# Three edits to a four-layer vision-transformer kernel: output residual moved by DMA, running sums ahead of the queries, last norm applied per token

## The chip, the cores and the metric

The kernel is one launch on one core of a Trainium2 chip. The core has TensorE (PE, matrix products; its weight loads are listed as PEld), VectorE (DVE), ScalarE (ACT), GpSimd (POOL), SyncE (SP, which here only issues DMA transfers) and 16 DMA engines. The metric is the device time of one execution in microseconds. Everything is float32, or float32 split into a high and a low part where a product has to be exact.

## The reference, cut to what matters

Sixteen images of 38 tokens (two class tokens and 36 patches) with 256 features pass through an embedding and four layers, each added to the stream `h`.

```python
h = tokens(x)                                              # (16, 38, 256)
h = h + L0_attn(layernorm(h))   # q, k = silu(x Wq), silu(x Wk); decay from a running sum of log_alpha
h = h + L0_ffn(layernorm(h))    # attention whose values and outputs go through chosen experts
h = h + L1_attn(layernorm(h))   # attention over the 16 images at one position
h = h + L1_ffn(layernorm(h))    # expert choice
return h

def layernorm(x, eps=1e-05):
    m = mean(x, -1); v = var(x, -1)
    return (x - m) / sqrt(v + eps)

# L0_attn, the part of the running sums
log_alpha = -softplus(x @ Wa + ba)          # (b, s, 16 heads)
cum = cumsum(log_alpha, axis=1)             # along the 38 tokens of an image
decay = exp(where(causal, cum_i - cum_j, -inf))
attn = (q @ k.T) * decay

# L1_ffn: 8 experts, 9 tokens of each image for each expert
probs = softmax(x @ choice_w.T)             # (b, s, 8)
G, I = top_k(swap(probs), k=9)
x_in = x[I]                                 # (b, 8, 9, 256)
out = zeros; out[I] += G * (silu(x_in @ w1) @ w2)
```

## The kernel before, in words

All work is laid out by hand on five instruction streams, one block for each engine, with semaphores between them. Nothing is reordered by a planner: the order in the code is the order on each engine, and the order of the PSUM tiles is a list that `psum_order` writes out by hand.

`h` is kept transposed: features on 128 partitions, two chunks of 128 (`KC`), and 608 columns, one for each token of the 16 images (38 each). Halves of 304 columns (8 images) are the unit of most steps; where tokens have to be on partitions there are six groups of 114 or 76 tokens (`GRP`). PSUM has eight banks: four in a ring (`ring`), which most tiles take in turn (a tile waits until the tile four places before it was read), and four accumulators (`acc`, also called `four`).

**First layer.** After the norm, PE makes a small product for log_alpha (`la`, L769), then the values of four head pairs (six tiles `v0`, L741 to L743, three products for each exact one), and then for each of eight head pairs `c`: queries `q0`, keys `k0`, the decay, scores, the gate `g0`. In the first of the eight (`c == 0`) the running sums stand between keys and decay: products with a triangular matrix (`cum_t`, L838, and `cum`, L842). ACT raises the decay to exponentials (L1430), twelve instructions for each `c`, and the scores (L870) need a bank that those exponentials free.

**Last layer.** The third layer ends with the product of L1150, and DVE adds it to `h` in four pieces (L2104), two for each half. Then `norm(3)` runs over features: PE averages `h` and its squares over the partitions (L697 to L710), ACT takes squares, logarithm and exponential, DVE makes the normed `hn` (L1686). From `hn` PE makes the routing logits (`route`, L1178, 64 columns of weights of which 8 are real) and the tokens with tokens on partitions (`x_tok`, L1186, transposes). DVE and ACT take the softmax over eight experts (L2110 to L2131), PE transposes the probabilities (L1197), DVE finds the nine largest (L2140 to L2152), PE brings the ranks back (L1206 to L1211), DVE makes the selection (`pick`, L2158). PE gathers (L1223), makes the scattering matrix (L1233), and then runs eight experts: hidden layer (`hid`, L1247) and output (`y`, L1258), in the order hid 0, hid 1, y 0, hid 2, y 1, ..., hid 7, y 6, y 7. At the end it transposes (L1267) and scatters (L1276) into the four accumulators, DVE copies those (L2180) to `res`, and four transfers write `out`.

The residual of the output is in those accumulators before anything is scattered: `residual(k)` transposes `h` into bank `k` by 8 products with the identity (L1165; the trace has two records for each product of float32). The four calls stand in PE's order at places where it had been waiting: two before `route`, one after the last `x_tok`, one before the last rank product.

The expert weights come in 16 transfers of 512 KB, two for each expert: transfer `m` holds the first matrix of expert `m // 2` if `m` is even and the second if it is odd. Six slots hold them, so SP issues transfer 6 and later ones (L645) only when the last product that read the slot's content is done: hid (m - 6) / 2 for an even `m`, y (m - 6) // 2 for an odd one. SP works through its list strictly in order.

## Time and profile before

| | |
|---|---|
| median of 3 runs | 419.09 us |
| lowest and highest | 417.63 and 420.25 us |
| the profiled execution | 416.32 us |
| its span in the profile | 414.5 us |
| PE busy | 387.0 us (93%) |
| DVE busy | 284.7 us (69%) |
| ACT busy | 194.5 us (47%) |
| POOL busy | 83.7 us (20%) |
| mean granted clock of TensorE, share of full speed | 0.995 |

The profile is that of one execution. All positions are microseconds from the start of its span, and the execution's own time is 1.8 us longer than the span. Busy shares are means over stages that differ much; what an edit is worth is read at its place, from the chain of waits and the order of time there. The granted clock has two levels in this trace, 1.00 (2.4 GHz) and 0.50 (1.2 GHz).

### The profile page before, as it was taken

How to read it: one execution, taken by the hardware profiler on the slowest of the kernel's cores; microseconds unless marked ns; L12 is line 12 of the kernel's file. 1: busy time of each engine (PE TensorE's matmuls, PEld its weight loads, DVE VectorE, ACT ScalarE, POOL GpSimd, SP SyncE). 2: the span in 40 equal slices, each digit the busy share in tenths (PEclk: the TensorE clock that was granted, in tenths of full speed). 3: DMA queues.
4: the chain of work that ended last, by engine and by line, in shares of the span. 5: the costliest groups of instructions: out<-in, count | busy, mean ns of one | idle time of the engine just before them, and what ended most of it. 6: DMA issues, size and time to landing. Idle time of an engine off the chain costs nothing.

```text
span 414.5 us, 8834 instructions
## 1 busy us (share of the span) xinstructions
PE 387.0 (93%) x3511; PEld 336.2 (81%) x3511; DVE 284.7 (69%) x567; ACT 194.5 (47%) x450; POOL 83.7 (20%) x58
## 2 busy tenths in 40 slices
PE   8899998999999789999999999999799979899996
PEld 5677887888888458898998999999795866799983
DVE  0586367947877987778994998799798688640112
ACT  1587576537677437761344254225405545322123
POOL 0344054516564422320000002000000050020000
PEclk9999899999999999999999999999999999999999
DMA  8726110100101010694441365266100000007812
GB/s 294 304 94 203 69 52 0 52 2 26 53 17 62 1 51 2 181 258 146 134 132 58 111 195 140 83 150 247 51 2 0 3 5 2 2 2 206 261 43 101
DMA packets 15400, 39.30 MB, mean 95 GB/s; under 512 B 2744, under 2 KB 3768, under 8 KB 15232
## 3 DMA queue, kind: packets, MB, share of 16 engines
q1 hardware_dynamic: 13776, 37.51, 28.9%
q10 hardware_dynamic: 1584, 1.23, 0.9%
q8 instruction: 28, 0.46, 0.4%
q14 instruction: 12, 0.10, 0.1%
HBM read 37.53 MB, written 1.20 MB: 93 GB/s over the span
## 4 chain that ended last, share of the span: by engine, by line
PE 73%; DVE 11%; ACT 5%; issue 3%; DMA 3%; POOL 2%; SPq 2%; DVEq 0%; ACTq 0%
PE ring L741 10%; PE ring L742 8%; PE ring L743 8%; PE acc L741 5%; PE acc L742 5%; PE acc L743 5%; PE ring L1247 4%; PE ring L1258 4%; PE ring L731 3%; SPq L607 2%; PE ring L870 2%; PE acc L676 2%; PE ring L799 2%; DMA raw<-in_pieces 2%; ACT region_x L1430 2%
## 5 line engine op out<-in xcount | busy, mean ns | idle before, releaser
L741 PE MATMUL ring<-hn_hi,w_hi 128*128 128x304 f32 x256 | 82.4, 322 | 2.5 <-POOL w_lo L2207 1.5
L742 PE MATMUL ring<-hn_lo,w_hi 128*128 128x304 f32 x256 | 77.6, 303 | 0.0
L743 PE MATMUL ring<-hn_hi,w_lo 128*128 128x304 f32 x256 | 77.2, 302 | 0.0
L741 PEld LDWEIGHTS ring<-hn_hi,w_hi 128*128 128x128 f32 x256 | 48.4, 189 | 7.5 <-POOL w_lo L2207 1.9
L741 PE MATMUL acc<-act_hl,w_hi 128*128 128x304 f32 x160 | 49.4, 309 | 4.2 <-POOL act_hl L2240 2.4
L742 PEld LDWEIGHTS ring<-hn_lo,w_hi 128*128 128x128 f32 x256 | 48.4, 189 | 0.1
L743 PEld LDWEIGHTS ring<-hn_hi,w_lo 128*128 128x128 f32 x256 | 48.5, 189 | 0.0
L742 PE MATMUL acc<-act_hl,w_hi 128*128 128x304 f32 x160 | 48.3, 302 | 0.0
L743 PE MATMUL acc<-act_hl,w_lo 128*128 128x304 f32 x160 | 48.1, 301 | 0.0
L2207 POOL TENSOR_TENSOR w_lo<-raw,w_hi 128x1024 fp32r<-128x1024 f32 (+1 forms) x16 | 36.9, 2317 | 45.2 <-ACT w_hi L1357 45.1
L1973 DVE TENSOR_TENSOR act_hl<-region_x 128x1216 fp32r<-128x1216 f32 x32 | 44.8, 1420 | 0.3
L741 PEld LDWEIGHTS acc<-act_hl,w_hi 128*128 128x128 f32 x160 | 30.1, 188 | 6.5 <-issue 5.2
L1357 ACT ACTIVATE w_hi<-raw 128x1024 fp32r<-128x1024 f32 (+1 forms) x30 | 29.8, 1006 | 5.6 <-DMA raw<-in_pieces 5.5
L742 PEld LDWEIGHTS acc<-act_hl,w_hi 128*128 128x128 f32 x160 | 30.1, 188 | 0.0
L743 PEld LDWEIGHTS acc<-act_hl,w_lo 128*128 128x128 f32 x160 | 30.1, 188 | 0.0
L1790 DVE SCALAR_TENSOR_TENSOR region_x<-region_x,ring 128x304 f32<-128x304 f32 x32 | 14.8, 470 | 19.1 <-ACT region_x L1398 19.0
L1944 DVE COPY_PREDICATED region_x<-region_x,ring 128x304 f32<-128x304 int32 x56 | 25.0, 495 | 2.6 <-PE ring L743 2.6
L1495 ACT ACTIVATE region_x<-region_x 114x456 f32<-114x456 f32 (+1 forms) x16 | 7.2, 452 | 40.3 <-DVE region_x L1915 40.3
L2176 DVE COPY region_x<-ring 128x288 f32<-128x288 f32 x8 | 3.7, 458 | 29.7 <-PE ring L1258 29.7
L1430 ACT ACTIVATE region_x<-ring,region_x 114x114 f32<-114x114 f32 (+1 forms) x96 | 23.1, 372 | 1.1 <-DVE region_x L1800 1.1
L2232 POOL TENSOR_TENSOR region_x<-region_x,minus_half 128x16 f32<-128x16 f32 x6 | 20.4, 3408 | 8.9 <-DVE region_x L1768 8.9
L1508 ACT ACTIVATE region_x<-region_x 114x114 f32<-114x114 f32 (+1 forms) x48 | 14.7, 369 | 14.1 <-DVE region_x L1926 13.9
(292 smaller groups left out, 774.2 us busy)
## 6 DMA issues: line engine op xcount, KB each, us to landing
raw<-in_pieces SPq DMA_DIRECT2D x26, 512.0 KB, 4.1
region_x<-onehot_rows SPq DMA_DIRECT2D x56, 152.0 KB, 3.9
region_x<-in_mlp SPq DMA_DIRECT2D x9, 512.0 KB, 4.8
raw<-in_mlp SPq DMA_DIRECT2D x7, 512.0 KB, 4.1
region_x<-in_patches SPq DMA_DIRECT2D x6, 288.0 KB, 5.4
csb<-in_csb SPq DMA_DIRECT2D x1, 1514.0 KB, 13.5
raw<-in_pieces SPq DMA_DIRECT2D x4, 256.0 KB, 3.1
out<-region_x SPq DMA_DIRECT2D x4, 256.0 KB, 2.0
```

Source lines behind the costliest of these rows:

```text
L741: mm(out, w[0][cols_w], x[0][cols_x], start=start, stop=False)
L742: mm(out, w[0][cols_w], x[1][cols_x], start=False, stop=False)
L743: return mm(out, w[1][cols_w], x[0][cols_x], start=False, stop=stop)
L1247: last = mm(p[:, i * n:(i + 1) * n], w_mlp[m % 6][:, at:at + 128], x_in[:, kc, e], start=(kc == 0), stop=(kc == KC - 1))
L1258: last = mm(p[:, mc * n:(mc + 1) * n], w_mlp[m % 6][:, at:at + 128], hid[(e - 1) % 2][:, f * n:(f + 1) * n], start=(f == 0), stop=(f == 3))
L1357: A(w_hi[:, n % SPLIT, 0:width], raw[:, n % RAW, 0:width], ACT.Copy).then_inc(hi_done, 1)
L1430: last = A(decay[i][0:r, x * r:(x + 1) * r], bank("decay", c, i)[0:r, x * r:(x + 1) * r], ACT.Exp, bias=cum[0:r, gi, hd:hd + 1])
L1790: V.scalar_tensor_tensor(dst[:, hf * HT:(hf + 1) * HT], tanh_qk[i], 1.0, bank(name, c, hf)[:, 0:HT], ALU.add, ALU.mult).then_inc(dve_evac, 1)
L1944: V.copy_predicated(vt[:, half], chosen[j % MASKS][:, half].bitcast(I32), data).then_inc(dve_evac, 1)
L1973: V.tensor_tensor(act_hl[:, :, o:o + T], gout_hl, chosen[i % MASKS].unsqueeze(1).to_broadcast([128, 2, T]), ALU.mult).then_inc(masked, 1)
L2207: G.tensor_tensor(w_lo[:, n % SPLIT, 0:width], raw[:, n % RAW, 0:width], w_hi[:, n % SPLIT, 0:width].bitcast(F32), ALU.subtract).then_inc( ...
L2232: G.tensor_tensor(gstd[l % 2], gvar[l % 2], minus_half[:, :], ALU.pow).then_inc(gstd_done, 1)
```

## The change

Three edits, with what they need around them.

1. **Residual by transfers.** The four `residual` calls go. ACT, having made `x_tok`, copies the same transposed tokens (of `h` itself now) to a second buffer `h_rows`, six copies. After the weight transfer `m == 10`, SP waits for these and issues 16 transfers, one for each image, 38 rows of 256 elements each, from `h_rows` to the rows of `res`. The scatter products start their banks afresh, and DVE's last four copies become additions to `res`. ACT (before `y_tok`, which shares memory with `h_rows`) and DVE (before the additions) wait for all 16.
2. **Running sums ahead of queries.** `cum_t` and `cum` move ahead of `q0` in `c == 0`, on PE, ACT and DVE alike. The weights of `la` are padded from 16 to 80 columns, and five small DVE instructions that prepare constants move to an earlier place.
3. **Last norm by tokens.** `norm(3)` goes. The logits are products of `h` itself with weights from which the mean over features was taken off (done once, in the second layer, with a product and a subtraction), and a ninth column gives each token's mean. A second set of products of the same size gives the mean of squares (`meansq3`), with tokens on partitions. DVE and ACT turn both into one scale and one offset for each token on tiny tiles, and ACT applies them when it copies `x_tok` out of PSUM, six copies instead of three. POOL has no part in it any more. PE is given 4 and 6 products into a spare bank in two places where it would wait (`keep_busy`).

```diff
@@ psum_order
             if c % 4 == 0:
                 for gi in range(6):
                     add("dve", "v0", c // 4, gi)
+            if c == 0:
+                for hf in halves:
+                    add("dve", "cum_t", hf)
+                add("dve", "cum")
             for hf in halves:
                 add("dve", "q0", c, hf)
...
-    norm(3)
     add("dve", "route")
+    add("dve", "meansq3")
...
@@ block.sync
                 sp.dma_start(w_mlp[m % 6], io["mlp"][:, m * PIECE:(m + 1) * PIECE]).then_inc(mlp_loaded[m % 6], 16)
+                if m == 10:
+                    sp.wait_ge(rows_copied, 6)
+                    for g, (t0, r) in enumerate(GRP):
+                        for i in range(r // S):
+                            b = t0 // S + i
+                            k, p, t = b // 4, b // 2 % 2, b % 2
+                            sp.dma_start(res[64 * t:64 * t + S, k, D * p:D * p + D],
+                                         h_rows[S * i:S * i + S, g, :]).then_inc(rows_moved, 16)
@@ block.tensor
                     if c == 1 and e == 5:
                         pe.wait_ge(dora_sq, 4)
                         p = open_tile("fro")
+                        pe.wait_ge(loaded["choice"], 16)
+                        for kc in range(KC):
+                            mm(p[:, 16:16 + E3], mean_set[:, :], choice3[:, kc, 0:E3], start=(kc == 0), stop=(kc == KC - 1))
...
-            norm(3)
-            residual(0)
-            residual(1)
...
+            for hf in range(2):
+                pe.wait_ge(out2_added, 2 * hf + 2)
+                for gi in BY_HALF[3 * hf:3 * hf + 3]:
+                    t0, n = GRP[gi]
                     for kc in range(KC):
+                        last = mm(route[0:n, gi * RC:(gi + 1) * RC], h[:, kc, t0:t0 + n], choice3[:, kc, :],
+                                  start=(kc == 0), stop=(kc == KC - 1))
             last.then_inc(tiles_filled, 1)
+            for hf in range(2):
+                pe.wait_ge(squared, 6 + hf + 1)
+                for gi in BY_HALF[3 * hf:3 * hf + 3]:
+                    t0, n = GRP[gi]
+                    for kc in range(KC):
+                        last = mm(meansq[0:n, gi * RC:(gi + 1) * RC], sq[:, hf, kc, t0 - hf * HT:t0 - hf * HT + n],
+                                  mean_set[:, 0:RC], start=(kc == 0), stop=(kc == KC - 1))
+            last.then_inc(tiles_filled, 1)
...
-            tokens_of(0)
-            tokens_of(1)
+            for g2 in range(3):
+                tokens_of(g2)
+            keep_busy(4, four[3])
             p = open_tile("probs_t")
...
-            tokens_of(2)
+            keep_busy(FILL3, four[3])
             p = open_tile("rank_t")
-            residual(2)
...
-            residual(3)
             pe.wait_ge(rank_done, 1)
...
-                              y_tok[0:72, b, :], start=False, stop=True, skip_group_check=True)
+                              y_tok[0:72, b, :], start=True, stop=True)
@@ block.scalar
-            norm(3)
+            nc.scalar.preload_act_table_set("natural_log_exp_and_others")
+            for hf in range(2):
+                act.wait_ge(out2_added, 2 * hf + 2)
+                act.wait_ge(tiles_filled, filled("meansq", 2, hf))
+                A(sq[:, hf], h[:, :, hf * HT:(hf + 1) * HT], ACT.Square).then_inc(squared, 1)
+            act.wait_ge(var_done, 7)
+            A(rstd3[0:GMAX], var3[0:GMAX], ACT.Ln).then_inc(act_step, 1)
+            stepped[0] += 1
+            act.wait_ge(act_step, stepped[0])
+            A(rstd3[0:GMAX], rstd3[0:GMAX], ACT.Exp, scale=-0.5).then_inc(rstd_done, 1)
...
+            for g in range(6):
+                r = GRP[g][1]
+                act.wait_ge(tiles_filled, filled("x_tok", g // 2))
+                last = A(x_tok[0:r, g, :], bank("x_tok", g // 2)[0:r, D * (g % 2):D * (g % 2) + D], ACT.Identity,
+                         bias=offset3[0:r, g:g + 1], scale=rstd3[0:r, g:g + 1])
+                if g % 2:
+                    last.then_inc(act_evac, 1)
+            for g in range(6):
+                r = GRP[g][1]
+                A(h_rows[0:r, g, :], bank("x_tok", g // 2)[0:r, D * (g % 2):D * (g % 2) + D],
+                  ACT.Copy).then_inc(rows_copied, 1)
...
+            act.wait_ge(rows_moved, 16 * B)
             for b2 in range(8):
@@ block.vector
+            for r, a, b in both:
+                last = V.tensor_tensor(offset3[0:r, a:b], mean3[0:r, a:b], mean3[0:r, a:b], ALU.mult)
+            settle(last)
+            dve.wait_ge(tiles_filled, filled("meansq3"))
+            for r, a, b in both:
+                last = V.tensor_tensor(var3[0:r, a:b], by_group(bank("meansq3")[0:r], a, b)[:, :, 0],
+                                       offset3[0:r, a:b], ALU.subtract)
+            last.then_inc(dve_evac, 1)
+            dve.wait_ge(dve_evac, evacuated("meansq3"))
+            V.tensor_scalar(var3[0:GMAX], var3[0:GMAX], 0.0, EPS, ALU.max, ALU.add).then_inc(var_done, 1)
+            dve.wait_ge(rstd_done, 7)
+            for r, a, b in both:
+                last = V.tensor_tensor(pwork[0:r, a:b, :], pwork[0:r, a:b, :],
+                                       rstd3[0:r, a:b].unsqueeze(2).to_broadcast([r, b - a, E3]), ALU.mult)
+            last.then_inc(shifted3, 1)
...
+            dve.wait_ge(rows_moved, 16 * B)
             for k in range(4):
                 dve.wait_ge(res_filled, k + 1)
-                V.tensor_copy(res[:, k, :], four[k][:, :]).then_inc(res_done, 1)
+                V.tensor_tensor(res[:, k, :], four[k][:, :], res[:, k, :], ALU.add).then_inc(res_done, 1)
```

How the order of the streams moves is shown at three places; the line numbers of the changed kernel differ by some ten to twenty. A bracket names the semaphores that an instruction waits for.

PE in the first layer, before: the last products of `v0` and the first of the queries, and then the end of the keys, the running sums (L838, L842) and the decay (L860).

```order
L743 MATMUL ring<-w_hi,hn_lo 76x512
L741 MATMUL ring<-hn_hi,w_hi 128x304 [waits dve_evac,lo_done]
...
L743 MATMUL ring<-hn_hi,w_lo 128x304
L838 MATMUL ring<-cst,region_x 64x114 [waits dve_evac,la_done]
L838 MATMUL ring<-cst,region_x 64x76
L842 MATMUL ring<-region_x,cst 114x16 [waits dve_evac]
L842 MATMUL ring<-region_x,cst 76x16 x2
L860 MATMUL ring<-cum_t,act_hl 128x456 [waits dve_evac,sel_set]
```

PE in the first layer, changed: the same places (L757 to L759 are the three products, L845 and L849 the sums, L876 the decay, L886 the scores).

```order
L759 MATMUL ring<-w_hi,hn_lo 76x512
L845 MATMUL ring<-cst,region_x 64x114 [waits dve_evac,la_done]
L845 MATMUL ring<-cst,region_x 64x76
L849 MATMUL ring<-region_x,cst 114x16 [waits dve_evac]
L849 MATMUL ring<-region_x,cst 76x16 x2
L757 MATMUL ring<-hn_hi,w_hi 128x304 [waits dve_evac,lo_done]
...
L876 MATMUL ring<-cum_t,act_hl 128x456 [waits dve_evac,sel_set]
L886 MATMUL ring<-region_x 114x114 [waits act_evac,dve_evac]
```

The sums went from between keys and decay to between values and queries; the scores still wait for ACT's exponentials.

PE in the last layer, changed: from the last product of the third layer to the rank product (L1183 `route`, L1191 `meansq3`, L1200 `x_tok`, L692 the products into the spare bank, L1212 `probs_t`, L1220 to L1224 `rank_t`).

```order
L1169 MATMUL acc<-region_x,small_w 128x304 x3
L1183 MATMUL ring<-small_w,h 114x64 [waits dve_evac,out2_added]
L1183 MATMUL ring<-small_w,h 114x64 [waits out2_added]
L1191 MATMUL ring<-mean,region_x 114x64 [waits squared]
L1200 MATMUL acc<-cst,h 114x128 x8
L1200 MATMUL acc<-cst,h 76x128 x4
L692 MATMUL acc<-csb 128x512 x4
L1212 MATMUL ring<-cst,region_x 32x38 [waits spread_done,dve_evac]
L692 MATMUL acc<-csb 128x512 x6
L1220 MATMUL ring<-cst,region_x 114x128 [waits dve_evac]
L1224 MATMUL ring<-cst,region_x 114x128 [waits rank_done]
```

Between the third layer and the logits nothing is left but the wait for `h`; the 32 residual products are gone.

SP at the end of the program, changed: the weight transfers (L653) and the residual's (L660).

```order
L653 DMA region_x<-in_mlp 128x1024 [waits tiles_filled] x3
L653 DMA raw<-in_mlp 128x1024 [waits tiles_filled] x2
L660 DMA region_x<-region_x 38x256 [waits rows_copied]
L660 DMA region_x<-region_x 38x256 x15
L653 DMA raw<-in_mlp 128x1024 [waits tiles_filled]
L653 DMA region_x<-in_mlp 128x1024 [waits tiles_filled] x3
L653 DMA raw<-in_mlp 128x1024 [waits tiles_filled]
L664 DMA out<-region_x 128x512 [waits res_done] x4
```

Transfers 11 to 15 of the weights now stand behind the 16 small ones; before, nothing stood between transfers 10 and 11.

## Rows read from the trace of the kernel before

**Rows 1.** The page: span, and the chain that ended last by engine.

```profile
span 414.5 us, 8834 instructions
PE 73%; DVE 11%; ACT 5%; issue 3%; DMA 3%; POOL 2%; SPq 2%; DVEq 0%; ACTq 0%
```

**Rows 2.** Stretches: from:to, length, busy time (instructions) of each engine, PEclk, DMA share, GB/s.

```profile
41.00:42.00 1.00, 0.24 (x4) 0.27 (x6) 0.00 (x0) 1.00 (x6) 0.00 (x0) 0.96 1.09 389
42.00:43.00 1.00, 1.00 (x14) 1.00 (x14) 0.00 (x0) 1.00 (x6) 0.00 (x0) 0.50 0.98 396
45.00:46.00 1.00, 1.00 (x12) 0.65 (x11) 0.00 (x0) 0.42 (x1) 0.00 (x0) 0.83 0.00 0
52.00:53.00 1.00, 0.25 (x2) 0.10 (x1) 0.89 (x2) 1.00 (x6) 0.00 (x0) 1.00 0.00 0
```

**Rows 3.** Chain that ended last, first layer: start, length, engine, tile, line.

```profile
37.73 1.19 PE ring L838 x12
41.76 1.77 PE ring L870 x16
45.34 0.44 PE ring L870 x8
53.21 1.06 PE ring L870 x16
55.30 0.43 PE ring L870 x8
```

**Rows 4.** Order of time, VectorE: the last step of log_alpha (start, busy; idle before).

```profile
32.23 0.56 DVE L1755 SCALAR_TENSOR_TENSOR region_x<-region_x 114x64 f32<-114x64 f32 x4 [0.31 <-ACT region_x L1388]
```

**Rows 5.** The chain that ended last, last layer up to the rank product.

```profile
352.52 1.90 PE acc L1165 x32
354.42 2.30 PE ring L1178 x24
357.05 0.28 DVE region_x L2114 x2
357.34 0.34 ACT region_x L1620 x2
361.69 1.02 PE acc L1165 x16
362.71 0.42 PE ring L1211 x2
```

**Rows 6.** Order of time, last layer: start, busy, engine, line, operation; brackets: idle before.

```profile
346.93 2.67 DVE L2104 SCALAR_TENSOR_TENSOR h<-acc,vec,h 128x304 f32<-128x304 f32 x4 [0.87 <-PE acc L1150]
356.54 1.04 PE L1186 MATMUL ring<-cst,hn 128*114 128x128 f32 x8
357.58 1.06 ACT L1625 ACTIVATE region_x<-ring 114x512 f32<-114x512 f32 x2
361.76 0.28 DVE L2152 TENSOR_TENSOR region_x<-region_x 128x114 f32<-128x114 f32 x1
364.06 4.15 PE L1223 MATMUL ring<-region_x 114*128 114x216 f32 x24 [0.29 <-DVE region_x L2158]
```

**Rows 7.** Order of time on SP: weight transfers 9 and 10, and 12.

```profile
380.17 0.80 SPq L645 DMA_DIRECT2D raw<-in_mlp  x2
384.46 0.43 SPq L645 DMA_DIRECT2D region_x<-in_mlp  x1
```

**Rows 8.** DMA issues (KB each, median us to landing); the mask transfers' issue times, ns.

```profile
region_x<-in_mlp SPq DMA_DIRECT2D x9, 512.0 KB, 4.8
L607 SPq DMA_DIRECT2D region_x<-onehot_rows x56: 444/596/1368, 169.7 to 276.2; - x56
```

**Rows 9.** DMA queues: packets, MB, time of packets as share of 16 engines' span.

```profile
q1 hardware_dynamic: 13776, 37.51, 28.9%
q10 hardware_dynamic: 1584, 1.23, 0.9%
```

**Rows 10.** Chain that ended last, at the start of hid 6.

```profile
391.90 1.96 PE ring L1247 x16
```

More of the change, by code:

```diff
@@ L218 @@
 IN_ACC.update({("v2", g): g for g in range(3)})
+IN_ACC.update({("x_tok", g): g for g in range(3)})
 RING_TILES = [t for t in PSUM_TILES if t[0] not in IN_ACC]
@@ L429, in build @@
         rest8, rest9, taken, slot = (cut(S) for _ in range(4))
-        cut(S * S - 24 - 4 * S)
+        mean3, var3, rstd3, offset3 = (cut(6) for _ in range(4))
+        cut(S * S - 24 - 4 * S - 24)
         assert cut.at <= NX
@@ L540, in build @@
         res_done = sem("res_done")
+        rows_copied = sem("rows_copied")
+        rows_moved = sem("rows_moved")
         def filled(*name):
@@ L820, in _ @@
                             last.then_inc(tiles_filled, 1)
+                    if c == 0:
+                        pe.wait_ge(la_done, 1)
+                        upto = const("neg_upto")
+                        for hf in range(2):
+                            p = open_tile("cum_t", hf)
+                            for gi, (t0, r) in enumerate(GRP):
+                                if t0 // HT == hf:
+                                    o = t0 - hf * HT
+                                    last = mm(p[0:64, o:o + r], la_twice[0:r, gi, :], upto[0:r, 0:r], start=True, stop=True)
+                            last.then_inc(tiles_filled, 1)
+                        p = open_tile("cum")
+                        for gi, (_, r) in enumerate(GRP):
+                            last = mm(p[0:r, gi * 16:gi * 16 + 16], upto[0:r, 0:r], la_twice[0:r, gi, 0:16],
+                                      start=True, stop=True)
+                        last.then_inc(tiles_filled, 1)
                     w = piece("qkgo", c)
@@ L1213, in _ @@
             first = open_tile("gather", 0)
-            keep_busy(3, first)
             pe.wait_ge(act_evac, evacuated("x_tok", 2))
@@ L1400, in _ @@
             for c in range(C0):
+                if c == 0:
+                    for hf in range(2):
+                        act.wait_ge(tiles_filled, filled("cum_t", hf))
+                        A(cum_t[0:64, hf * HT:(hf + 1) * HT], bank("cum_t", hf)[0:64, 0:HT],
+                          ACT.Copy).then_inc(cum_hi_done, 1)
                 if c < C0:
@@ L1417, in _ @@
                     if c == 0:
-                        for hf in range(2):
-                            act.wait_ge(tiles_filled, filled("cum_t", hf))
-                            A(cum_t[0:64, hf * HT:(hf + 1) * HT], bank("cum_t", hf)[0:64, 0:HT],
-                              ACT.Copy).then_inc(cum_hi_done, 1)
                         act.wait_ge(dve_evac, evacuated("cum"))
@@ L1621, in _ @@
             last.then_inc(exp3_done, 1)
-            for g2 in range(3):
-                r = GRP[2 * g2][1]
-                act.wait_ge(tiles_filled, filled("x_tok", g2))
-                A(x_tok[0:r, 2 * g2:2 * g2 + 2, :], bank("x_tok", g2)[0:r, :].rearrange("p (g n) -> p g n", g=2),
-                  ACT.Copy).then_inc(act_evac, 1)
+            act.wait_ge(offset3_done, 1)
+            for g in range(6):
[9 more added lines that the diff above has]
+                  ACT.Copy).then_inc(rows_copied, 1)
             A(scatter_t[0:72, T:T + PAD], h_all[0:72, KC * T:], ACT.Copy)
@@ L1802, in _ @@
                     last.then_inc(dve_evac, 1)
+                if c < C0:
+                    if c == 4:
+                        v_tiles(1)
+                    for i in range(4):
+                        name, hf = ("q0", "k0")[i // 2], i % 2
+                        dst = (q0, k0)[i // 2][c % 2]
+                        dve.wait_ge(tanh_done, 4 * c + i + 1)
+                        V.scalar_tensor_tensor(dst[:, hf * HT:(hf + 1) * HT], tanh_qk[i], 1.0,
+                                               bank(name, c, hf)[:, 0:HT], ALU.add, ALU.mult).then_inc(dve_evac, 1)
                 if c >= 2:
@@ new lines, in _ @@
+            last.then_inc(dve_evac, 1)
+            dve.wait_ge(dve_evac, evacuated("meansq3"))
+            V.tensor_scalar(var3[0:GMAX], var3[0:GMAX], 0.0, EPS, ALU.max, ALU.add).then_inc(var_done, 1)
+            dve.wait_ge(rstd_done, 7)
+            for r, a, b in both:
+                last = V.tensor_tensor(pwork[0:r, a:b, :], pwork[0:r, a:b, :],
+                                       rstd3[0:r, a:b].unsqueeze(2).to_broadcast([r, b - a, E3]), ALU.mult)
+            last.then_inc(shifted3, 1)
@@ L2117, in _ @@
+            for r, a, b in both:
+                last = V.scalar_tensor_tensor(offset3[0:r, a:b], mean3[0:r, a:b], -1.0, rstd3[0:r, a:b],
+                                              ALU.mult, ALU.mult)
+            last.then_inc(offset3_done, 1)
             dve.wait_ge(exp3_done, 1)
```

97 lines of the change are left out of this document (33 added, 64 removed).

## The prediction, made before the changed kernel was run

> **What bounds the kernel now.** I read the page first: PE has 73% of the chain that ended last and DVE 11% [rows 1], so what leaves PE's stream, or lets PE start earlier, counts in full, and work on ACT, POOL or DMA counts only where PE waits for it. Then, as the edits touch three places, I read the chain, the order of time and the stretches at each.
>
> First layer, 41 to 46: PE is busy 0.24 of the microsecond from 41, runs at clock 0.50 from 42, and is at 1.00 again late in the one from 45 [rows 2]. Before it fell, PE had made the thin products of the running sums (from 37.73) [rows 3] and then waited for ACT's exponentials.
>
> Last layer, 347 to 364: the chain goes once through PE, DVE and ACT. `h` is complete at 346.93 + 2.67 = 349.60 [rows 6]; after the norm come 1.90 us of residual products and 2.30 of logits; ACT's softmax exponential starts at 357.34; and the last residual call (361.69, 1.02 us) holds up the rank product at 362.71 [rows 5], for which DVE had been ready at 361.76 + 0.28 = 362.04 [rows 6].
>
> Experts, 370 to 402: PE has no gap. Weight transfer 10 is issued by 380.17 + 0.80 = 380.97 and transfer 12 at 384.46 [rows 7]; a transfer lands 4.8 us after its issue [rows 8]; hid 6, the reader of transfer 12, starts at 391.90 [rows 10]. So this transfer has 391.90 - (384.46 + 4.8) = 2.6 us to spare, and it is needed before transfer 11, as y 5 follows hid 6.
>
> **The change, part by part** (positions are those of before; gains upstream move both sides alike).
>
> *Running sums ahead of queries.* No product is added. The stall for the exponentials stays: ACT must still take the keys' tanh before them. What goes is the clock's fall. From the first scores to the second part PE took 45.34 - 41.76 = 3.58 us; the same work for the next head pair took 55.30 - 53.21 = 2.09 [rows 3], and there PE had idled just as long (0.25 busy) with dense queries and keys before it, and the clock stayed at 1.00 [rows 2]. In the new order dense products stand on both sides of the sums. Gain 1.5 us; bounds 0 (it falls all the same) and 1.7 (half of the 3.4 us or so at 0.50 [rows 2]). A wait is added ahead of the queries, for log_alpha; DVE has it at 32.23 + 0.56 = 32.79 [rows 4], and PE asks for it about 24 products before 37.73, some 3.5 us, so near 34.2: it costs nothing, and cover is 1.4 us. The small DVE steps moved are early work that nothing waits for, at 0. The wider weights of `la` (80 columns): the 64-column logits take 2.30/24 = 0.096 us a record [rows 5], so at worst 0.024 each, 0.6 in all, if time went by columns; I take 0, as the weight loads of 114 columns stay. Their 64 KB more take 0.16 us of DMA at 396 GB/s for 0.98 of the engines [rows 2], behind the first inputs: 0.
>
> *Weights without their mean.* Two products of 8 columns (4 records) in a stage that PE bounds, at 0.1 each, as the logits [rows 5]: 0.4. DVE gets three tiny steps there, up to 0.3 more. I take +0.5; bounds 0.3 and 0.8.
>
> *Norm by tokens and no residual, up to the softmax.* The logits' second half may start when `h` is complete at 349.60; 12 records at 0.096 end at 350.8. The squares' products, 24 records of the same form, end at 353.1; ACT's square of the second half, now without a wait for PE's mean, fits before its use. Then five small steps follow in turn: subtract, clamp, logarithm, exponential, multiply, at 0.27 each (nearest: 0.28 for a pair of DVE steps and 0.34 for a pair of ACT steps [rows 5]): 1.35. ACT's softmax exponential then starts near 354.45 instead of 357.34: gain 2.9, bounds 2.4 (0.37 a step) and 3.3. Its continuation to the spread probabilities is unchanged. Beside it PE makes 12 transposes at 0.13 (1.04/8 [rows 6]) and the 4 spare products, done by about 355.7, before the probabilities come near 356.3.
>
> *Residual out of the ranks.* The rank product can start 0.13 after DVE's 362.04, not at 362.71: gain 0.5, bounds 0.3 and 0.6. The 6 spare products stand in the DVE chain of 2.4 us, and end before it.
>
> *ACT's twelve copies* at no more than 0.53 each (1.06/2 for twice the columns [rows 6]): the six for `x_tok` end by 354.8 + 3.2 = 358.0, ahead of the gather (364.06 - 3.4 = 360.7), the six for the residual by 361.2, long before SP asks. 0. If the cover went, each would cost 0.3 to 0.5. DVE's last additions read the same 512 columns as the copies did: 0.
>
> So far 1.5 + 2.9 + 0.5 - 0.5 = 4.4 us gained, bounds 1.9 and 5.3.
>
> *The 16 transfers.* They are issued behind transfer 10, and transfers 11 to 15 stand behind them on SP and in the same queue. No transfer of before has a number of rows that 16 or 8 doesn't divide; these have 38. The packets' price: q1's average is 139 ns (0.289 x 16 x 414.5 us / 13776) for 2.7 KB, q10's 38 ns for 0.78 KB [rows 9]; on the line through both a row of 1 KB takes 51 ns; by the full rate of 396 GB/s / (16 x 0.98) [rows 2] it takes 41. I take 46. The whole is 608 rows. Bounds: shared by all 16 engines, 38 x 46 ns = 1.75 us; in equal shares of whole rows, 38 goes only on two engines (or one), and 304 x 46 ns = 14.0 us on each of the two. I take two engines: with 128, 64 and 8 rows equal shares is what every transfer so far could have had, and nothing in the rows speaks for unequal ones; it is the least certain step here.
>
> The Trainium skill's page "DMA: Bandwidth & Descriptors", section "Why a DMA increments its semaphore by 16 and not by 1", says that a transfer uses the largest number of engines up to 16 that divides the slowest dimension, and always the lowest-numbered ones; by it, these use the same two. No row here shows it, and it speaks against this change.
>
> With two engines: these have transfer 10's share until about 384, then 14.0 us of small rows to 398, then transfers 11 and 12, each 512 KB at 404 GB/s = 1.3 us. Transfer 12 is there near 400.7 instead of 389; hid 6 starts 8.8 us late. Bounds of this stall: 6.5 (41 ns a row, started 1 us sooner) and 10.5. Transfers 13 to 15 then come 1.3 us after one another, sooner than the 1.96 us that PE takes for a matrix [rows 10], so no second stall. PE idles almost 9 us there and the clock will have fallen; one low stretch as in the first layer costs about 1.7; bounds 0 and 3.4 (two such). ACT and DVE wait for the rows only at 402 and later, when they have landed.
>
> Sum: -4.4 + 8.8 + 1.7 = +6.1 us on the profiled execution's 416.3 (span 414.5 and 1.8 around it): 422.4. That execution was 2.8 below the median of 419.1, so the median comes to **425.2 us**. This case's own range is 421.5 to 428.5. Over 1% is 4.2 us.
>
> **The rivals.**
> - *Shared by all engines, SP late.* The rows need 2 us; only the issue counts: 16 at 0.40 (two in 0.80 [rows 7]) to 0.60 us (the masks' [rows 8]) take 6.4 to 9.6 from 380.97, two more issues bring transfer 12's to 387.8 to 391.0, and it lands at 392.6 to 395.8: a stall of 0.7 to 3.9, say 2. Time 419.1 - 4.4 + 2 = 416.7, not slower. For it: sixteen engines serve all large transfers. It decides against my forecast from about eight engines on.
> - *Everything hidden.* As this, but issues of 0.33 or less and quick landings: 419.1 - 4.4 = 414.7, faster by 1%.
> - *One engine, or the issue blocked by a full queue* behind 304 rows: 28 us of rows; stall 22: about 438. Against it: equal shares allow two engines.
> - *The clock falls again* in the first layer, or in the thinner last one, within the forecast: +1.5, 426.7.
>
> **How the numbers follow.** Two engines: 0.62 (0.50 of it over 423.3, 0.12 within 1%). Shared, SP late: 0.19, all within 1%. Hidden: 0.15, faster. One engine or a blocked queue: 0.04. Slower 0.54, same 0.31, faster 0.15. The range reaches from 415.0 to 428.5: about 0.55 of the first case, the second, and a part of the third near its edge make 0.8.
>
> **What would show it.** First layer: clock 1.00 from 40 to 46 and scores spaced by 2.1 us. Last layer: 3.4 us less between the third layer's last addition to `h` and the first gather. Experts: a gap of PE before hid 6 that a DMA of the weights ends, a low clock behind it, and the DMA share low (two engines of 16, 0.13) for some 14 us. It would be wrong if the DMA share were high and short there, if PE had no gap before hid 6, or if the small rows took much less than 41 ns each.

## The result, and the profile after

| | before | changed |
|---|---|---|
| median of 5 runs each, us | 419.09 | 426.95 |
| lowest and highest | 416.36 and 421.13 | 423.91 and 427.80 |
| the profiled execution (before: not one of the five) | 416.32 | 423.91 |
| its span | 414.5 | 421.6 |
| mean granted clock | 0.995 | 0.988 |

The changed kernel is slower by 1.8%: ratio 1.018, 95% interval 1.012 to 1.024. Between the medians lie 7.9 us, between the profiled executions 7.6; 6.1 had been forecast.

The page of the changed kernel: the span, busy times of the engines, the chain that ended last by engine, and the clock in 40 slices of the span.

```profile
span 421.6 us, 8774 instructions
PE 383.7 (91%) x3470; PEld 334.3 (79%) x3470; DVE 281.4 (67%) x572; ACT 195.5 (46%) x455; POOL 82.5 (20%) x57
PE 73%; DVE 11%; ACT 4%; SPq 3%; issue 3%; POOL 2%; DMA 2%; DVEq 0%; ACTq 0%
PEclk9999999999999999999999999999999999999599
```

PE and POOL do less than before, and the span is 7.1 us longer. Compared with [rows 1], SPq (the issue of transfers on SP) has risen from 2% to 3% of the chain, and the one slice with a low clock lies near 396. The waits of PE (line waited at, who released it: us in total, times, longest) name the place.

```profile
PE ring L1259 <- DMA region_x<-in_mlp: 11.3, 1, 11.3
PE ring L886 <- ACT region_x L1444: 2.9, 3, 1.0
```

L1259 is the hidden layer of an expert. There is one wait of 11.3 us for a DMA; the next in total is that for the exponentials, 2.9 us in three waits of at most 1.0. The chain through that stall (start, length, engine, line), with 16 rows of L660, the row transfers, of which the first, the slowest and the last are shown:

```profile
375.11 0.71 SPq L660
...
381.73 1.13 SPq L660
...
386.47 0.58 SPq L660
387.09 1.10 SPq L653
388.24 9.01 DMA region_x<-in_mlp
397.29 4.08 PE ring L1259 x16
401.38 1.96 PE ring L1270 x16
```

SP works through the 16 row transfers from 375.11 to 387.05 (11.94 us), then issues weight transfer 11 and, at 388.24, weight transfer 12. This lands 9.0 us later, at 397.25, and hid 6 starts. It runs for 4.08 us instead of the 1.96 of [rows 10]. The stretches (from:to, length, busy times, PEclk, DMA share, GB/s) show what the DMA engines did meanwhile:

```profile
374.00:376.00 2.00, 2.00 (x18) 2.00 (x18) 0.46 (x1) 0.41 (x1) 0.00 (x0) 1.00 0.78 203
382.00:384.00 2.00, 2.00 (x19) 2.00 (x18) 0.46 (x1) 0.41 (x1) 0.00 (x0) 1.00 0.16 51
386.00:388.00 2.00, 0.00 (x0) 0.00 (x0) 0.46 (x1) 0.00 (x0) 0.00 (x0) 1.00 0.13 43
388.00:390.00 2.00, 0.00 (x0) 0.00 (x0) 0.00 (x0) 0.00 (x0) 0.00 (x0) 1.00 0.68 132
392.00:394.00 2.00, 0.00 (x0) 0.00 (x0) 0.00 (x0) 0.00 (x0) 0.00 (x0) 0.50 1.04 326
398.00:400.00 2.00, 2.00 (x10) 2.00 (x10) 0.00 (x0) 0.32 (x1) 0.00 (x0) 0.50 0.13 53
402.00:404.00 2.00, 2.00 (x18) 2.00 (x18) 0.46 (x1) 0.00 (x0) 0.00 (x0) 1.00 0.00 0
```

A share of 0.13 is 2 engines of 16. The small rows' own packets last from 379.2 to 394.1, 15.0 us without a break, at a median of 49 ns for each KB. The weights that SP has issued from 387.09 on begin to move at 388.8, on the engines that carry no rows (0.68), and from 390 on the share is near 1.00; on the two with the rows they come last. So transfer 12, issued at 388.24, is complete only 3.1 us after the last row. PE idles, the clock is at 0.50 from before 392 until after 400, and is 1.00 again at 402.

Ahead of the experts the edits did gain. In the first layer (chain, then one stretch):

```profile
33.56 1.19 PE ring L845 x12
40.95 1.06 PE ring L886 x16
43.04 0.43 PE ring L886 x8
41.00:42.00 1.00, 1.00 (x17) 0.89 (x17) 0.00 (x0) 1.00 (x6) 0.00 (x0) 1.00 1.03 412
```

The running sums stand at 33.56, 4.2 us sooner than the 37.73 of [rows 3]. The two parts of the scores are 2.09 apart instead of 3.58, with the clock at 1.00. In the last layer (order of time):

```profile
344.46 2.68 DVE L2138 SCALAR_TENSOR_TENSOR h<-acc,vec,h 128x304 f32<-128x304 f32 x4 [0.87 <-PE acc L1169]
357.25 1.42 DVE L2214 TENSOR_TENSOR region_x<-ring,cst 114x576 f32<-114x576 f32 x2 [0.57 <-PE ring L1224]
358.15 4.15 PE L1235 MATMUL ring<-region_x 114*128 114x216 f32 x24 [0.94 <-DVE region_x L2214]
```

`h` is complete at 344.46 + 2.68 = 347.14 and the gather starts at 358.15: 11.01 us, where before it was 364.06 - 349.60 = 14.46 [rows 6]. That is 3.45 less, for 3.4 forecast.

The account of the profiled executions: the gather starts 5.9 us sooner (364.06 against 358.15). The stall adds 11.3, the low clock behind it 4.08 - 1.96 = 2.1. Together -5.9 + 11.3 + 2.1 = +7.5, and DVE's last step, which ends the kernel's work, starts at 418.49 instead of 410.97: +7.5. What follows that step inside the span is 0.4 us shorter than before, and what an execution takes outside its span is 2.3 us instead of 1.8; the kernel before and e6_sums_only show 1.8 to 1.9 there in every execution, the kernels with the norm by tokens 2.2 to 2.4. No run shows why.

### The profile page after: what moved, and what is told of

Same layout as the page of the kernel before. It is cut to its first block, busy times and chain, and to the rows that moved or that the text cites. A ratio compares the mean times of both kernels' runs of the same rounds, so it can differ in the third digit from the quotient of the medians.

```text
span 421.6 us, 8774 instructions
## 1 busy us (share of the span) xinstructions
PE 383.7 (91%) x3470; PEld 334.3 (79%) x3470; DVE 281.4 (67%) x572; ACT 195.5 (46%) x455; POOL 82.5 (20%) x57
## 4 chain that ended last, share of the span: by engine, by line
PE 73%; DVE 11%; ACT 4%; SPq 3%; issue 3%; POOL 2%; DMA 2%; DVEq 0%; ACTq 0%
PE ring L757 11%; PE ring L758 9%; PE ring L759 9%; PE acc L757 5%; PE acc L758 5%; PE acc L759 5%; PE ring L1259 3%; PE ring L747 3%; SPq L660 3%; PE ring L1270 2%; DMA region_x<-in_mlp 2%; PE ring L886 2%; PE acc L692 2%; PE ring L815 2%; ACT region_x L1444 2%
## 5 line engine op out<-in xcount | busy, mean ns | idle before, releaser
L757 PE MATMUL ring<-hn_hi,w_hi 128*128 128x304 f32 x256 | 82.0, 320 | 2.0 <-POOL w_lo L2264 1.6
L759 PE MATMUL ring<-hn_hi,w_lo 128*128 128x304 f32 x256 | 76.9, 300 | 0.0
L757 PEld LDWEIGHTS ring<-hn_hi,w_hi 128*128 128x128 f32 x256 | 48.2, 188 | 6.7 <-POOL w_lo L2264 1.9
L757 PE MATMUL acc<-act_hl,w_hi 128*128 128x304 f32 x160 | 49.4, 309 | 4.2 <-POOL act_hl L2297 2.4
L759 PEld LDWEIGHTS ring<-hn_hi,w_lo 128*128 128x128 f32 x256 | 48.1, 188 | 0.0
L759 PE MATMUL acc<-act_hl,w_lo 128*128 128x304 f32 x160 | 48.1, 301 | 0.0
L757 PEld LDWEIGHTS acc<-act_hl,w_hi 128*128 128x128 f32 x160 | 30.1, 188 | 6.3 <-issue 5.0
L759 PEld LDWEIGHTS acc<-act_hl,w_lo 128*128 128x128 f32 x160 | 30.1, 188 | 0.0
L1259 PE MATMUL ring<-region_x 128*128 128x144 f32 x96 | 14.6, 312 | 11.3 <-DMA region_x<-in_mlp 11.3
L1259 PEld LDWEIGHTS ring<-region_x 128*128 128x128 f32 x96 | 13.9, 212 | 11.5 <-DMA region_x<-in_mlp 11.5
```

What stands on the lines that cost most here:

```text
L757: mm(out, w[0][cols_w], x[0][cols_x], start=start, stop=False)
L759: return mm(out, w[1][cols_w], x[0][cols_x], start=False, stop=stop)
L1259: last = mm(p[:, i * n:(i + 1) * n], w_mlp[m % 6][:, at:at + 128], x_in[:, kc, e], start=(kc == 0), stop=(kc == KC - 1))
```

## The experiments

Three questions stood open. Is it the number of DMA engines that carry the rows, SP's issue of sixteen transfers, or both, that holds up the weights? Are the other edits worth what the trace of one execution says? And is the order of the running sums worth anything in the time, as it is in that trace? Each experiment starts from the changed kernel unless it says otherwise, and each ratio is to runs of the kernel before on the same chip (medians there 417.6 to 418.1 us).

**e1_no_rows: without the row transfers.**

```diff
-                if m == 10:
-                    sp.wait_ge(rows_copied, 6)
...
-            act.wait_ge(rows_moved, 16 * B)
-            dve.wait_ge(rows_moved, 16 * B)
```

> The changed kernel without its 16 residual transfers and without the two waits for them (its output lacks the residual). If the transfers alone cause the gap of 11.3 us before hid 6 and the low clock behind it (2.1 us), the gap is gone and the span falls from 421.6 to about 408.2, 1.5% below the kernel before; PE's chain up to the first gather stays at 358.2. If something else in the last layer is slow (the additions at the end, the six more copies of ACT), a part of the 7 us of loss stays and the span is above 410.

Measured: median 414.0 us, ratio 0.989 (0.984 to 0.995), and no wait of PE for a DMA among the experts. All that the change loses is thus lost through the row transfers and the waits for them: 1.018 against 0.989 is 12 us. The profiled execution had a span of 412.9, longer than expected, since its clock fell in three other places; the page's line of it shows them:

```profile
PEclk9999999999999999999999999999899998989999
```

At a mean clock of 1.00 one run had a span of 409.2, and the two of before at 1.00 412.8 and 413.6. The other edits are worth 3.6 us by the medians (417.6 against 414.0). The sum of the prediction had 4.4, but of other terms: 3.45 of it are seen in the last layer, and the 1.5 for the running sums are not found in the median by the last two experiments.

**e2_48_rows: 26% more bytes, on more engines.** The ten rows more carry nothing that is read.

```diff
-                            sp.dma_start(res[64 * t:64 * t + S, k, D * p:D * p + D],
-                                         h_rows[S * i:S * i + S, g, :]).then_inc(rows_moved, 16)
+                            sp.dma_start(res[64 * t:64 * t + 48, k, D * p:D * p + D],
+                                         h_rows[S * i:S * i + 48, g, :]).then_inc(rows_moved, 16)
```

> The changed kernel with transfers of 48 rows instead of 38 (the ten more rows are read and written where nothing is used), at the same place. Two causes are to be told apart. (a) Two engines carry everything: with 48 rows, which 16 divides, the rows spread over 16 engines, the DMA share in the stretch rises from 0.14 to 0.3 or more, and the small packets end with their issue. (b) SP's issue itself, 16 in 11.9 us: if that stays at 0.75 us each, weight transfer 12 is still issued near 388.2 and lands near 393, a gap of PE of about 7 us instead of 11.3, span near 417. If the slow issue came from the two full queues, the issues fall to 0.4 to 0.6, and the gap to 1 to 4 us, span 409 to 413. If 38 rows were not the reason for the low share, nothing changes: gap 11, span 421.

Measured: 420.4 us, ratio 1.008 (1.005 to 1.012). Waits, and SP in order of time:

```profile
PE ring L1259 <- DMA region_x<-in_mlp: 5.9, 1, 5.9
379.24 11.21 SPq L660 DMA_DIRECT2D region_x<-region_x  x16
383.00:384.00 1.00, 1.00 (x11) 1.00 (x10) 0.00 (x0) 0.41 (x1) 0.00 (x0) 1.00 0.84 268
386.00:388.00 2.00, 2.00 (x19) 2.00 (x17) 0.46 (x1) 0.41 (x1) 0.00 (x0) 1.00 0.30 80
```

In the last of these rows the small rows move alone: a share of 0.30 is more than four engines' worth, though SP feeds them no faster than before. In the one above it they have just come free behind the weights, and 249 rows of 46 ns end in one microsecond, or 12 us of packets' time, which takes more than ten engines. With 26% more bytes the stall is halved. The DMA is no longer what holds up the weights, as its packets are done in 8.7 us; what is left is SP, which needs 11.21 us for sixteen issues and puts transfer 12 out at 391.12. It lands 4.85 us later, as a weight transfer did before the change (4.8). SP's issue is thus a second limit, close behind the first; in the changed kernel it is hidden, as the rows there outlast it.

**e3_short_rows: 38 rows, a quarter of the bytes.** Three quarters of the residual are missing in its output.

```diff
-                            sp.dma_start(res[64 * t:64 * t + S, k, D * p:D * p + D],
-                                         h_rows[S * i:S * i + S, g, :]).then_inc(rows_moved, 16)
+                            sp.dma_start(res[64 * t:64 * t + S, k, D * p:D * p + 64],
+                                         h_rows[S * i:S * i + S, g, 0:64]).then_inc(rows_moved, 16)
```

> The changed kernel with 16 transfers of 38 rows of 64 elements instead of 256 (three quarters of the residual are left out). The number of rows and so of engines and of packets stays; a packet should take 20 ns or less instead of 49. If SP's issue is slow by itself, it stays at 11.9 us for 16, transfer 12 is issued near 388 and the gap is about 7 us; if it is slow because two queues are full, it falls to below 0.6 each and the gap to 1 to 4 us.

Measured: 419.95 us, ratio 1.004 (1.001 to 1.008).

```profile
PE ring L1259 <- DMA region_x<-in_mlp: 4.4, 1, 4.4
379.60 9.94 SPq L660 DMA_DIRECT2D region_x<-region_x  x16
384.00:386.00 2.00, 2.00 (x18) 2.00 (x18) 0.00 (x0) 0.54 (x2) 0.00 (x0) 1.00 0.16 27
```

Its packets take 18 ns each, so that two engines (share 0.16) keep up with SP. The 4.4 us that are left come from the issue alone: 9.94 / 16 = 0.62 us each with the pause behind it. That is the lower of the two issue times expected, and still the stall is a little above the 1 to 4 us expected with it. The stall of the change splits into these 4.4 and 11.3 - 4.4 = 6.9 us that the two engines' work adds, by its own length and by slowing some of SP's issues (11.94 us for the sixteen instead of 9.94).

**e9_37_rows: one row less in each transfer.**

```diff
-                            sp.dma_start(res[64 * t:64 * t + S, k, D * p:D * p + D],
-                                         h_rows[S * i:S * i + S, g, :]).then_inc(rows_moved, 16)
+                            sp.dma_start(res[64 * t:64 * t + 37, k, D * p:D * p + D],
+                                         h_rows[S * i:S * i + 37, g, :]).then_inc(rows_moved, 16)
```

> The changed kernel with transfers of 37 rows instead of 38, so that the last row of each image doesn't get its residual (the output is wrong there). Nothing else differs, and there is less to move. If a transfer of whole rows is shared out in equal parts, 37 goes on one engine alone: 592 rows at the 49 ns that a row of 1 KB took here are 29 us on it. SP's last issue of them would end later still if the queue fills up, the weights behind them could not be complete before some 379 + 29 + 3 = 411, and the PE gap before hid 6 would be 22 to 28 us instead of 11.3, with a DMA share near 0.06 in it. The rival, that the issue on SP alone holds up the weights (11.9 us of it), gives the same 11 us gap and the same 0.13 to 0.16 share as 38 rows. If rows are shared out unequally the gap is below 11.

Measured, in one run: 440.5 us. Wait, one stretch, SP in order of time, and the chain:

```profile
PE ring L1259 <- DMA region_x<-in_mlp: 24.4, 1, 24.4
396.00:398.00 2.00, 0.00 (x0) 0.00 (x0) 0.00 (x0) 0.00 (x0) 0.00 (x0) 0.50 0.07 22
377.62 24.51 SPq L660 DMA_DIRECT2D region_x<-region_x  x16
403.98 8.85 DMA region_x<-in_mlp
```

This is the plainest of the experiments: 3% less to move makes the kernel some 13 us slower, and the gap is longer by as much. The share is 0.07, one engine of 16, and the gap is 24.4 us. SP's issues take 1.3 to 2.2 us each from the fifth on, where most took 0.6. Their mean with the pause, 1.78 us, is the time of one transfer's rows on one engine (37 at 49 ns, 1.8 us): SP waits for the rows in the queue. Whole rows in equal shares is what the DMA does here: 38 on two engines, 37 on one. The prediction's rival "one engine, or the issue blocked by a full queue" is what this kernel does; its price there, 438 us, is near what was measured.

The Trainium skill's page "DMA: Bandwidth & Descriptors", section "Why a DMA increments its semaphore by 16 and not by 1", has this as a rule (the largest number of engines up to 16 that divides the slowest dimension on both sides of the transfer). The traces of 37 and 38 rows agree with it, at shares of 0.07 and 0.13 in their gaps, and that of 48 rows doesn't contradict it, with more than ten engines.

**e4_48_spread: 48 rows, four transfers behind each of weight transfers 8, 10, 12 and 14.**

```diff
-                if m == 10:
+                if m in (8, 10, 12, 14):
                     sp.wait_ge(rows_copied, 6)
-                    for g, (t0, r) in enumerate(GRP):
-                        for i in range(r // S):
+                    images_at = [(g, i) for g, (_, r) in enumerate(GRP) for i in range(r // S)]
+                    for g, i in images_at[2 * m - 16:2 * m - 12]:
```

> Transfers of 48 rows, and four behind each of the weight transfers 8, 10, 12 and 14 instead of 16 behind transfer 10. Four issues take 1.6 to 3.0 us, SP has about 3.1 us between one pair of weight transfers and the next, and the rows spread over all engines: every weight transfer is issued within 0.5 us of when its slot comes free, PE has no gap, the clock stays at 1.00 through the experts, span near 408.3 (as without transfers), ratio to the kernel before about 0.985. If small transfers cost PE in another way (packets that hold up the weights), a gap of 0.5 to 2 us is left before some expert.

Measured: 413.9 us, ratio 0.990 (0.985 to 0.994), no wait for weights. Four issues take 2.4 to 3.1 us, which fit between two weight transfers. The gain is smaller than the 1.5% expected, which was worked out for a clock of 1.00 throughout; the profiled execution had three falls of it outside the experts, and a span of 413.2. It does all that the changed kernel does, and is faster than both kernels.

**e5_38_spread: the same order with 38 rows.** The edit is that of e4_48_spread, with `S` rows.

> The transfers of 38 rows again, but four behind each of the weight transfers 8, 10, 12 and 14, so that SP is never late. What is left is the queue of the two engines alone. Four transfers give each of the two engines 76 rows at 49 ns = 3.7 us, and two weight transfers 2.5 us more, against 3.9 us between pairs: a backlog that grows by 2.3 us a pair. If two engines carry the small rows, a gap of PE of 1 to 4 us in all comes before hid 6, hid 7 or y 7, and it is a DMA that ends it; if SP's issue was the whole cause of the gap in the changed kernel, there is none, as with 48 rows.

Measured: 419.1 us, ratio 1.005 (1.001 to 1.009).

```profile
PE ring L1259 <- DMA region_x<-in_mlp: 4.4, 2, 2.2
381.72 4.22 SPq L660 DMA_DIRECT2D region_x<-region_x  x4
390.40 2.23 PE L1259 MATMUL ring<-region_x 128*128 128x144 f32 x16 [2.21 <-DMA region_x<-in_mlp]
```

The two kernels differ by ten rows in 48 that nobody reads, and by 5 to 6 us (ratio 1.005 against 0.990). So two engines with rows in the weights' queue, without the block of sixteen issues, cost 4.4 us before two hidden layers (and 0.8 in two smaller waits). That SP would never be late, as expected, did not hold: the last two sets of four issues took 4.2 and 4.0 us where 48 rows took 2.4 and 3.1, so a part of the 4.4 may come through SP, whose issues lengthen while rows wait. With its two gaps of 2.2 us the clock stayed at 1.00, and the products behind them took 2.23 us, as undisturbed ones do in this view, where one gap of 4.4 (e3_short_rows) was followed by a hidden layer of 4.21.

**e8_from_act: 38 rows, issued by ScalarE,** two transfers behind each expert's hidden layer.

```diff
@@ block.sync
-                if m == 10:
-                    sp.wait_ge(rows_copied, 6)
...
@@ block.scalar
+                act.wait_ge(rows_copied, 6)
+                images_at = [(g, i) for g, (_, r) in enumerate(GRP) for i in range(r // S)]
+                for g, i in images_at[2 * e:2 * e + 2]:
...
+                    act.dma_start(res[64 * t:64 * t + S, k, D * p:D * p + D],
+                                  h_rows[S * i:S * i + S, g, :]).then_inc(rows_moved, 16)
```

> The transfers of 38 rows issued from ScalarE, two behind each expert's hidden layer, so that SP's list holds weights alone. The two engines carry the same 15 us of small rows, but from another queue. If the gap came because the weights stood behind the rows in one queue (and behind their issue on SP), there is no gap or one below 1 us: margin of a weight transfer 2.6 us, its share on the two engines slowed at most to half (1.3 us more). If the load of the two engines alone is what matters, a gap of 2 us or more stays. The DMA share between weight transfers should again be near 0.13 at times.

Measured: 413.0 us, ratio 0.990 (0.985 to 0.995), no wait for weights. A stretch with weights and rows together, one behind the last weights, and a pair of issues:

```profile
386.00:388.00 2.00, 2.00 (x17) 1.99 (x17) 0.46 (x1) 0.41 (x1) 0.00 (x0) 1.00 0.76 186
396.00:398.00 2.00, 2.00 (x19) 2.00 (x18) 0.00 (x0) 0.41 (x1) 0.00 (x0) 1.00 0.13 44
370.43 1.35 ACTq L1666 DMA_DIRECT2D region_x<-region_x  x2
```

The rows are as many and as badly shared out as in the change (share 0.13 where they move alone, 47 ns a packet), but they stand in another queue, two transfers at a time, and the weights pass them: when the last weights are complete, at 395.6, 404 of the 532 rows issued by then are done, and the other 128 still wait. How much of the gain is owed to the other queue and how much to the thinner spacing (two transfers for each expert, not four for each of four) no run separates. ACT has room for 1.2 to 1.35 us of issue an expert.

**e10_act_48: both together.** The edit is that of e8_from_act with 48 rows.

> The transfers from ScalarE's queue, two behind each expert's hidden layer, with 48 rows instead of 38. On its own queue neither the engines' share nor SP's issue delays the weights, so this should be worth no more than the 413.0 us of 38 rows from ScalarE: 413 to 414, ratio 0.99, with no wait of PE for a DMA among the experts. If two engines loaded with rows slowed the weights (each of which needs all sixteen), a part of a us would be gained: 412.5. What it tells apart is small; it is run as the version that would be kept.

Measured: 412.4 us, ratio 0.987 (0.982 to 0.992), with a span of 409.1 at clock 1.00. Its interval and that of e8_from_act overlap; what the last ten rows are worth there is not told apart, and that of e4_48_spread overlaps too. It has the lowest median of the versions with a whole output, 1.3% under the kernel before and 3% under the change.

**e6_sums_only: the kernel before, with the running sums ahead of the queries and nothing else.**

```diff
             if c % 4 == 0:
                 for gi in range(6):
                     add("dve", "v0", c // 4, gi)
+            if c == 0:
+                for hf in halves:
+                    add("dve", "cum_t", hf)
+                add("dve", "cum")
```

(and the same order on PE, ACT and DVE)

> The kernel before with nothing but the running sums ahead of the queries. My forecast gave this edit 1.5 us, all of it from a fall of the clock near 42 in the one execution profiled. If that fall belongs to the old order, this kernel is 1 to 1.7 us faster in the median (ratio 0.996 to 0.998) and its profile shows clock 1.00 from 40 to 46. If the fall is one of those that come at another place in each execution, the median doesn't move (ratio 0.999 to 1.001), its best executions are the 413.6 us of span of the kernel before, and its profile may show falls elsewhere.

**e7_sums_back: e4_48_spread with the sums back behind the keys.** The edit is the reverse of that one.

> The variant with 48 rows spread over four places, with the running sums put back between keys and decay. The rest of the gain, the last norm by tokens without residual products, should then be seen alone: 3.4 us less up to the first gather. If the order of the sums is worth nothing, its median is that of the same variant with the sums ahead (413.9); if it is worth 1.5 us, it is 415.4.

Measured: e6_sums_only 416.9 us, ratio 0.999 (0.996 to 1.002); e7_sums_back 413.8 us, ratio 0.991 (0.987 to 0.995), against 413.9 for the same kernel with the new order. The same second in both (e6_sums_only first, then e7_sums_back):

```profile
43.00:44.00 1.00, 1.00 (x8) 0.82 (x10) 0.96 (x2) 0.53 (x3) 0.00 (x0) 1.00 0.20 80
43.00:44.00 1.00, 1.00 (x13) 0.93 (x10) 0.00 (x0) 1.00 (x6) 0.00 (x0) 0.50 0.92 370
```

The fall of the clock behind the sums is in both traces of the old order and in none of the ten of the new. The median hardly moves all the same. The profile of e6_sums_only has falls elsewhere (to 0.50 from 141.1 to 144.5 and from 359.5 to 363.0). That a fall avoided here brings one there isn't shown; shown is only that no gain can be measured, where the intervals would leave room for one of up to 1.5 us at their edge.

One fall that the prediction had among its rivals, in the thinner last layer, is in the traces of e1_no_rows to e4_48_spread: the clock is at 0.50 for 3.4 us near 361 to 365, and the first gather takes 5.82 us instead of 4.15. In the changed kernel's trace and in those of the five other experiments with the norm by tokens it takes 4.15. So that layer can pay 1.7 us in an execution, and how often it does isn't known.

## Why the prediction came out as it did

Forecast were 425.2 us, slower, range 415.0 to 428.5; measured 426.95. The mechanism named was the right one: rows on two engines, weights behind them in one queue, a gap before hid 6, a low clock behind it. One of its terms was mis-sized, beyond its own bounds, and another is not found in the median. That the total comes so near is in part luck: in the profiled executions the stall and the clock cost 2.9 us more than forecast, and the lead at the gather was 5.9 instead of 4.4, of which 0.67 is scatter.

- *The stall: forecast 8.8 (6.5 to 10.5), measured 11.3.* The step that failed is the working of this term, in three pieces. The small rows began to flow alone about 1 us later than taken: positions upstream moved by 5.9 us, so 384 became 378.1, and they began at 379.2. They took 15.0 instead of 14.0, as a packet was 49 ns, not 46 (medians: 48 until the weights began to move at 388.8, and 59 from then on). And the two weight transfers behind them took 397.25 - 394.1 = 3.1 instead of 2.6. These sum to 2.6, the miss being 2.5. That the working let the two engines alone set the stall was right for this kernel: transfer 12 had been issued 5.9 us before the last row was done. What it left out is how close the next limit stands. SP's issue was costed in a rival alone, at 0.40 to 0.60 each; it was 0.57 to 1.13, and with engines that keep up it holds the weights for 4.4 us (e3_short_rows) or 5.9 (e2_48_rows). In that rival, "shared by all engines, SP late", the stall was to be 2 us and the time 416.7; e2_48_rows, which is that rival as a kernel, came to 420.4.
- *Two engines, "the least certain step": right*, and shown by the shares 0.13 (38 rows) and 0.07 (37), with more than ten engines for 48 rows.
- *Clock behind the gap: forecast 1.7, measured 2.1.* It costs the first hidden layer only.
- *Norm by tokens and residual out of the ranks: 2.9 + 0.5 = 3.4, measured 3.45.* From `h` complete to the start of `pick` it is 10.10 or 10.11 us in the change and in the nine experiments with these edits, and 13.56 before.
- *Running sums: forecast 1.5 (0 to 1.7).* In the two profiled executions 2.09 against 3.58, as forecast, by the row. As a term of the median it is not to be found (e6_sums_only, e7_sums_back). The term took a fall avoided in one place of the trace for time gained in the whole, which the medians don't bear out. (Its reading of the stretches was slightly off: the clock was back at 45.34, a third into the microsecond from 45 and not late in it. The 3.4 us at 0.50 are right.) The wait for log_alpha cost nothing, as taken.
- *Weights without their mean: forecast a loss of 0.5.* Not visible. The lead of the changed kernel in the profile was 2.3 us at the second part of the scores (45.34 against 43.04) and 2.5 when `h` was complete (349.60 against 347.14); a loss of half a microsecond would have to hide behind a gain of that size which no edit explains.
- *A difference that no term held:* the values of the first layer started 0.67 us sooner in the changed kernel's execution. It is scatter between executions: the same start lies between 24.9 and 27.5 us in the profiles of the experiments. The 5.9 us at the gather hence flatter the edits by it.
- *No second stall, ACT's copies, DVE's additions: at nothing, as measured.* Weight transfers 13 to 15 came in time, and the stall at hid 6 was the only one for weights.

The chances: the case that came about had 0.62 and was itself split over and within 1%. The 1.8% lies in its larger part. The rival of one engine or a full queue (0.04) came about only with 37 rows, near its price.

## What to carry to other kernels

Before a DMA with an odd number of rows goes into a queue that feeds the critical engine, divide: 38 rows ran on two engines, 37 on one, and ten rows of padding, which brought more than ten engines to work, halved the stall. Then count the issues, 0.6 us each on the issuing engine, between the loads that stand behind them; small transfers go a few at a time between those, or on a queue where nothing urgent waits. And the time of a low-clock stretch in a profile is not a gain to be had until a run with the edit alone shows it in the median.

## What the runs showed that had not been expected

- An issue from SBUF to SBUF takes SP 0.57 to 0.60 us where one of 512 KB of weights takes 0.33 to 0.43 (`384.46 0.43` in [rows 7]); in the block of sixteen it rose to 1.13 at times with rows on two engines and to 1.3 to 2.2 with rows on one; with 48 rows one issue of the sixteen took 1.69.
- Bytes and time can part wholly: 37 rows 24.4 us of stall, 38 rows 11.3, 48 rows 5.9.
- A packet of 256 bytes took 18 ns in the median, one of 1 KB 46 to 51, and one of 1 KB 59 in the changed kernel while weights moved on the other engines.
- The same idle time cost differently by how it was cut: one gap of 4.4 us was followed by a hidden layer of 4.21 us instead of 1.96, two gaps of 2.2 us left the clock at 1.00.
- Falls of the clock come at different places in executions of one kernel: the mean granted clock of the kernel before ranged from 0.977 to 1.00 beside the experiments, and its span from 412.4 to 418.8, the five slowest of 55 executions (up to 424.3) left out.
